# Reordering loads, evictions, squares and products around the two ends of the first layer's stage in an eight-core two-layer kernel

**Profiler page.** How to read it: one execution, slowest core, us unless ns; L and a number is a source line. 1 busy time by engine, 2 the same in 40 slices (tenths; PEclk the granted TensorE clock), 3 DMA queues, 4 the chain that set the end, 5 groups by cost and what they waited for, 6 DMA issues and landing times.

```text
span 835.6 us, 13364 instructions; the slowest of 8 cores (827.5 to 835.6 us)
## 1 busy us (share of the span) xinstructions
PE 750.1 (90%) x4224; PEld 358.0 (43%) x4224; DVE 631.9 (76%) x921; ACT 605.4 (72%) x760; POOL 216.6 (26%) x423
## 2 busy tenths in 40 slices
PE   5577799999999999996995996499999999999994
PEld 4333344544444454542542452244454444544442
DVE  5603999999899998996689455779697979795624
ACT  5435788988998979889675854868777778765444
POOL 3100101000010101200000207138474757572503
PEclk8879999999999999998997998599999999999998
DMA  7993100508050230612696550545353525311112
GB/s 165 239 173 55 74 29 5 197 2 279 24 202 2 63 140 9 256 39 83 117 146 208 141 193 21 202 134 170 127 177 110 193 102 187 116 52 51 49 53 102
DMA packets 31494, 97.90 MB, mean 117 GB/s; under 512 B 2496, under 2 KB 6592, under 8 KB 31424
## 3 DMA queue, kind: packets, MB, share of 16 engines
q1 hardware_dynamic: 23088, 84.46, 29.0%
q0 software_dynamic: 8336, 12.58, 10.2%
HBM read 76.06 MB, written 33.55 MB: 131 GB/s over the span
## 4 chain that ended last, share of the span: by engine, by line
PE 64%; DVE 12%; issue 9%; DMA 6%; ACT 5%; POOL 3%; DVEq 0%; POOLq 0%; ACTq 0%; SPq 0%
PE PS L478 32%; PE PS L448 18%; PE PS L576 10%; DMA w_b<-wi 5%; PE PS L470 3%; DVE gb L998 3%; ACT junk L629 2%; DVE dq L967 2%; DVE bnst L935 1%; PE PS L460 1%; DVE r L954 1%; PE PS L487 1%; POOL tmp L306 1%; DVE tb L990 1%; DMA xin<-x 1%
## 5 line engine op out<-in xcount | busy, mean ns | idle before, releaser
L448 PE MATMUL PS<-xc,w_a 128*128 128x512 bf16 x512 | 119.3, 395 | 20.3 <-ACT ob L694 8.5
L448 PE MATMUL PS<-xc,w_b 128*128 128x512 bf16 x512 | 114.3, 385 | 5.0 <-DMA w_b<-wi 5.0
L576 PE MATMUL PS<-xc,w_a 128*128 128x512 bf16 x512 | 111.8, 379 | 0.9 <-DVE xc L1049 0.9
L478 PE MATMUL PS<-w_c,hb 128*128 128x512 bf16 x512 | 111.9, 379 | 0.0
L448 PEld LDWEIGHTS PS<-xc,w_a 128*128 128x128 bf16 x512 | 51.3, 101 | 87.4 <-issue 32.5
L959 DVE TENSOR_TENSOR_SCAN ub<-r,ub,cap 128x512 f32<-128x512 bf16 x64 | 82.2, 1284 | 7.2 <-DVE r L954 1.2
L317 POOL TENSOR_SCALAR tmp<-mv 128x2 f32<-128x2 f32 x16 | 6.6, 415 | 292.4 <-DVE mv L938 292.4
L998 DVE TENSOR_TENSOR_SCAN gb<-gb,hcar,tb 128x512 f32<-128x512 f32 x64 | 77.0, 1266 | 3.2 <-DVE tb L990 3.2
L448 PEld LDWEIGHTS PS<-xc,w_b 128*128 128x128 bf16 x512 | 50.4, 99 | 65.5 <-issue 8.4
L576 PEld LDWEIGHTS PS<-xc,w_a 128*128 128x128 bf16 x512 | 50.0, 98 | 61.5 <-issue 1.4
L478 PEld LDWEIGHTS PS<-w_c,hb 128*128 128x128 bf16 x512 | 49.6, 98 | 61.5 <-issue 2.5
(11 more groups left out here) (126 smaller groups left out, 1307.9 us busy)
## 6 DMA issues: line engine op xcount, KB each, us to landing
xin<-x SPq DMA_DIRECT2D x44, 512.0 KB, 6.0
qt<-y SPq DMA_DIRECT2D x32, 512.0 KB, 4.6
y<-ob SPq DMA_DIRECT2D x31, 512.0 KB, 3.2
y<-ob SPq DMA_DIRECT2D x7, 2048.0 KB, 10.4
ub<-x SPq DMA_DIRECT2D x12, 512.0 KB, 6.2
gb<-x SPq DMA_DIRECT2D x8, 512.0 KB, 4.8
w_a<-wr POOLq DMA_DIRECT2D x2, 1024.0 KB, 24.5
w_b<-wi POOLq DMA_DIRECT2D x2, 1024.0 KB, 36.3
```

Source lines behind the costliest of these rows:

```text
L448: mm = pe.matmul(bank(m), wsb[name][:, k, m * 128:(m + 1) * 128], xc[:, k, :], start=(k == 0), stop=(k == KC - 1))
L478: mm = pe.matmul(bank(j), act[:, k, s * 128:(s + 1) * 128], rhs(k)[:, half * 512:(half + 1) * 512], start=(k == 0), stop=(k == KC - 1))
L576: mm = pe.matmul(bank(m), wsb["fk"][:, k, m * 128:(m + 1) * 128], xk[:, k, :], start=(k == 0), stop=(k == KC - 1))
```

**Starting point.**

| what | us |
|---|---|
| time, median of 3 runs | 836.9 (836.75 to 871.49) |
| profiled execution, its time | 837.22 |
| profiled execution, span of the slowest core | 835.6 (cores 827.5 to 835.6) |
| TensorE matmul busy | 750.1 |
| VectorE busy | 631.9 |
| ScalarE busy | 605.4 |

**Reference program.**

```python
# x: (8, 4096, 1024)
def layer_a(x):                      # recurrent layer
    xc = causal_depthwise_conv(x)    # 4 taps
    r, i = sigmoid(xc @ Wr.T + br), sigmoid(xc @ Wi.T + bi)
    a = sigmoid(log_a) ** (8 * r)
    b = sqrt(clip(1 - a * a, 1e-6)) * (i * xc)
    log_A = clip(cumsum(log(clip(a, 1e-7))), -80)
    h = exp(log_A) * cumsum(b * exp(-log_A))
    return rmsnorm(h @ out_w.T, norm_w)
def layer_b(x):                      # mu mixes each token with the one before it
    r = sigmoid(mix(x, mu_r) @ W_r.T)
    k = square(relu(mix(x, mu_k) @ W_k.T))
    return r * (k @ W_v.T)
x = x + layernorm(layer_a(layernorm(x)))
x = x + layernorm(layer_b(layernorm(x)))
```

**Change tried.** The load of norm_w, the loads of chunk 2's x and the load of ow wait for the second half of wi. Both exponentials of chunk 0 stand behind the next chunk's evictions of the convolution. In chunk 6 two squares and the evictions of o are placed elsewhere. Chunk 7's o is stored tile by tile, each with a semaphore of its own. Between the layers, mul_q(1) goes behind mul_u and scan_h, square_q(1) behind the sigmoids, square_o(2) between the evictions of o, mul_q(2), square_q(2) and q_scale(2) ahead of what they followed, and ln4_rstd of chunk 0 is split over two passes.

```diff
--- before.py
+++ after.py
@@ -38,6 +38,7 @@
     "vecs", "nwl",
     "lx0", "lx1", "lx2", "lx3",
     "sto",
+    "stl0", "stl1", "stl2", "stl3",
     "lQ0", "lQ1", "lQ2", "lQ3",
     "sty0", "sty1", "sty2", "sty3",
     "w_wr0", "w_wr1", "w_wi0", "w_wi1", "w_ow", "w_fr", "w_fk", "w_fva", "w_fvb",
@@ -228,14 +229,16 @@
 
             def store_o(c):
                 on.wait_ge("oe", SUB * (c + 1))
-                src = ob[:, :, :] if c < LAST else gbt
-                sp.dma_start(rows(y_h, c), src).then_inc(S["sto"], 16)
+                sp.dma_start(rows(y_h, c), ob[:, :, :]).then_inc(S["sto"], 16)
 
             def load_q(c):
                 for s in range(SUB):
                     if c >= 1:
                         on.wait_ge("x2", SUB * (c - 1) + s + 1)
-                    on.wait_ge("sto", 16 * (c + 1))
+                    if c < LAST:
+                        on.wait_ge("sto", 16 * (c + 1))
+                    else:
+                        on.wait_ge("stl%d" % s, 16)
                     sp.dma_start(qt[s][:, :], rows(y_h, c, s)).then_inc(S["lQ%d" % s], 16)
 
             def load_X(c, s):
@@ -247,12 +250,13 @@
             for s in range(SUB):
                 on.wait_ge("ln1", s + 1)
                 load_x(1, s)
-            sp.dma_start(nw[:, :], bass.AP(normw_h, 0, [[0, 128], [1, D]])).then_inc(S["nwl"], 16)
             for c in range(NCH):
                 if c == 0:
+                    on.wait_ge("w_wi1", 16)
                     for s in range(SUB):
                         on.wait_ge("ln1", SUB + s + 1)
                         load_x(2, s)
+                    sp.dma_start(nw[:, :], bass.AP(normw_h, 0, [[0, 128], [1, D]])).then_inc(S["nwl"], 16)
                 if c + 3 < NCH:
                     for s in range(SUB):
                         on.wait_ge("ln1", SUB * (c + 2) + s + 1)
@@ -271,9 +275,11 @@
             for s in range(SUB):
                 load_X(1, s)
             load_q(2)
-            store_o(LAST)
-            on.wait_ge("sto", 16 * NCH)
             for s in range(SUB):
+                on.wait_ge("oe", SUB * LAST + s + 1)
+                sp.dma_start(rows(y_h, LAST, s), gbt[:, s, :]).then_inc(S["stl%d" % s], 16)
+            for s in range(SUB):
+                on.wait_ge("stl%d" % s, 16)
                 load_X(2, s)
             load_q(3)
             for c in range(1, NCH + 1):
@@ -400,7 +406,7 @@
                 if c + 1 < NCH:
                     halo(c + 1)
                 if c == 0:
-                    on.wait_ge("ln1", 2 * SUB)
+                    on.wait_ge("w_wi1", 16)
                     weight("ow", "w_ow")
                 if c + 2 < NCH:
                     ln1_rstd(c + 2, 0)
@@ -421,17 +427,13 @@
                     weight_fv(fvb, 4, "w_fvb")
             ln3_rstd(1)
             for c in range(NCH):
-                if c >= 2:
+                if c >= 1:
                     ln4_rstd(c - 1, tiles(c - 1)[2])
                     ln4_rstd(c - 1, tiles(c - 1)[3])
-                if c == 0:
-                    for s in tiles(0):
-                        ln4_rstd(0, s)
                 if c + 2 < NCH:
                     q_scale(c + 2)
-                if c >= 1:
-                    ln4_rstd(c, tiles(c)[0])
-                    ln4_rstd(c, tiles(c)[1])
+                ln4_rstd(c, tiles(c)[0])
+                ln4_rstd(c, tiles(c)[1])
                 if c + 2 < NCH:
                     ln3_rstd(c + 2)
             ln4_rstd(LAST, 2)
@@ -798,34 +800,34 @@
                             elif c == 5:
                                 square_q(0, s)
                     sig_i(c, m)
-                    if i == 3 and c == 0:
-                        exp_s(0, 0)
-                        exp_g(0, 0)
                 if c == LAST - 1:
                     square_x2(0, 0)
                     square_x2(0, 1)
                 if c < LAST:
-                    for m in order(c + 1):
+                    for i, m in enumerate(order(c + 1)):
+                        if i == 4 and c == LAST - 1:
+                            square_x2(0, 2)
+                            square_x2(0, 3)
                         evict_xc(c + 1, m)
                 first, second = side(c, 0), side(c, 1)
                 to = [j // 2 for j in order(c - 1)[::2]]
                 if c == 0:
+                    exp_s(0, 0)
+                    exp_g(0, 0)
                     exp_s(0, 1)
                     exp_g(0, 1)
                     sqrt(0, 0)
                     sqrt(0, 1)
                 elif c == LAST - 1:
+                    evict_o(c - 1, to[0])
                     exp_s(c, first)
                     exp_g(c, first)
-                    sqrt(c, first)
-                    square_x2(0, 2)
-                    square_x2(0, 3)
-                    evict_o(c - 1, to[0])
                     exp_s(c, second)
                     exp_g(c, second)
+                    evict_o(c - 1, to[1])
+                    sqrt(c, first)
+                    evict_o(c - 1, to[2])
                     sqrt(c, second)
-                    evict_o(c - 1, to[1])
-                    evict_o(c - 1, to[2])
                     evict_o(c - 1, to[3])
                 elif c < LAST:
                     exp_s(c, first)
@@ -858,30 +860,29 @@
                 if c == 0:
                     for h in range(4):
                         relu(0, h)
-                    for s in range(SUB):
-                        square_q(1, s)
                     sig_f(0, 0)
                     cast_h(LAST, side(LAST, 0))
                     sig_f(0, 1)
+                    sig_f(0, 2)
                     cast_h(LAST, side(LAST, 1))
+                    sig_f(0, 3)
+                    for s in range(SUB):
+                        square_q(1, s)
                     for s in range(SUB):
                         square_x2(1, s)
-                    sig_f(0, 2)
-                    sig_f(0, 3)
                     for s in range(SUB):
                         evict_o(LAST, s)
+                        square_o(2, s)
                     for s in range(SUB):
                         evict_t3(1, s)
                     for s in range(SUB):
-                        square_o(2, s)
+                        square_q(2, s)
                     for s in tiles(0):
                         square_v(0, s)
+                    for s in range(SUB):
+                        square_x2(2, s)
                     norm4(0, tiles(0)[0])
                     norm4(0, tiles(0)[1])
-                    for s in range(SUB):
-                        square_q(2, s)
-                    for s in range(SUB):
-                        square_x2(2, s)
                     continue
                 else:
                     if c + 2 < NCH:
@@ -1162,12 +1163,12 @@
                         ln1_norm(c + 2, s)
             mix_r(0)
             halo_f(0)
+            for i in range(2):
+                mul_u(LAST, side(LAST, i))
+            for m in order(LAST):
+                scan_h(LAST, m)
             for s in range(SUB):
                 mul_q(1, s)
-            for i in range(2):
-                mul_u(LAST, side(LAST, i))
-                for m in order(LAST)[4 * i:4 * i + 4]:
-                    scan_h(LAST, m)
 
             for c in range(NCH):
                 if c == 0:
@@ -1177,16 +1178,16 @@
                         square_k(0, hf)
                     for s in range(SUB):
                         norm3(1, s)
+                    for s in range(SUB):
+                        mul_q(2, s)
                     shift_diff(1)
                     mix_k(1)
                     for j in groups(0):
                         evict_v(0, j)
+                    for s in range(SUB):
+                        add_x2(2, s)
                     mix_r(1)
                     halo_f(1)
-                    for s in range(SUB):
-                        mul_q(2, s)
-                    for s in range(SUB):
-                        add_x2(2, s)
                     continue
                 else:
                     ty = tiles(c - 1)
```

**Estimate beforehand.** The prediction took TensorE to bound the kernel, busy 750.1 of 835.6 us. Gains of 12 + 3 + 15 + 3 + 1 = 34 us, less 2 for new waits, gave 805 us, range 795 to 820.

**After the run.** New time over old: 0.9522, so faster.

The changed kernel took 796.2 us (median of 4 runs, 796.03 to 798.4) against 836.8 us before; the ratio is 0.9522 (95% interval 0.9501 to 0.9544), 40.0 us less on 836.8. The profiled execution has a span of 794.5 us on its slowest core (787.5 to 794.5). In some executions the cores of one die show a lower granted clock than the others and the time is longer; the comparisons leave these out.

The account below looks back on a forecast made before the run.

Parts of the forecast that it names:

- The start: Start of the kernel, TensorE waiting for wr and wi: later loads and moved exponentials save 12 us.
- 7.5 us of transfer: At the start: keeping chunk 2's x and normw (2.6 MB) behind wi takes out about 7.5 us.
- 4.2 us of wait: Chunk 0: moving the exponentials behind the evictions removes the convolution's wait of 4.2 us.
- 1.3 us of a table load: Chunk 0: moving the exponentials behind the evictions also removes about 1.3 us of table load.
- The exponentials: Chunk 0's exponentials behind the evictions: removes the convolution's 4.2 us wait and about 1.3 us of table load.
- the rival forecast: Late x and ow loads and squares make new waits of 8 and 12 us; about 832 us, chance of same 0.09.
- Chunk 6: Chunk 6's reordering: may give 1 us.
- The products of chunk 1 behind mul_u: Between the layers: both mul_u first remove 8 of 9.3 us of wait, about 5 come back; 3 us counted.
- the give-back: Between the layers: about 5 us come back through chunk 1's later squares of q and the third normalization.
- Chunk 2's normalization: TensorE's longest wait, 17.7 us: earlier products, squares and q_scale save some 15 us, plus 3 us of avoided low clock.
- The 2 us taken off for new waits: Whole kernel: 2 us subtracted from the summed gain of 34 us for new waits.

**Why the forecast of 805 us was right, and which of its terms were off.**

The forecast was 805 us with a range of 795 to 820 us; measured were 796.2 us, a fall of 40 us where 32 were forecast, and near the low end of the range. The direction and the main mechanism held: waits of TensorE at the start and between the layers became shorter or went away. Three terms were wrong in size: chunk 6 and the start were put too low, chunk 1's products too high.

**Main cause of the outcome.** The kernel is bound by TensorE, and the change took waits out of its path in three places: at the start (loads of wr and wi, 10.1 us, and the convolution behind chunk 0's exponentials, 5.7 us), at chunk 2's normalization (TensorE's wait there fell from 17.7 to 3.2 us, and putting GpSimd's order back alone cost 12.0 us), and in chunk 6 (8.3 us). These four parts, put back one by one, cost 36.1 us; a fifth, chunk 1's products, had cost 2.3 us; some 6 of the 40 us have no run of their own. The engines do nearly the same work as before; ScalarE alone is busy 5.9 us less, mostly by four table loads of 1.28 us.

**The start: forecast 12 us, measured 15.8 us in the trace.** The terms, 7.5 us of transfer, 4.2 us of wait and 1.3 us of a table load, add up to 13 us, and the forecast wrote 12. The reading was right: x of chunk 2 and norm_w stood in the DMA engines' way. The size came from the mean rate of the hardware queue over the kernel, 84.46 MB in 29.0% of the span or some 350 GB/s, which makes 7.5 us for 2.6 MB; putting the loads back cost 10.1 us, and the landing of wi moved by 10.7 us (26.5 against 37.2 us). In the first 58.5 us of the kernel before, the DMA engines were busy 97% of the time and moved 194 GB/s, so the mean over the whole kernel was too fast a rate for this stretch. Whether ow's load, which had been issued at 37 us, before wi had landed, has a share in the difference, no run tells, since all three loads were put back together. The exponentials: forecast 5.5 us (4.2 us of wait and 1.3 us of a table load), measured 5.7 us. No give-back came through VectorE: it had itself stood waiting 7.1 us for the second half's sigmoids, and moved forward with them. The new waits of 8 us that the rival forecast expected of the late loads of x and ow did not come either: chunk 0's product with ow starts 16.0 us earlier, behind a wait of 0.4 us.

**Chunk 6: forecast 1 us, measured 8.3 us by putting it back, 10.8 us of lead in the trace. This is the step that failed.** The forecast looked for TensorE's idle time only at the start and between the layers, and chunk 6 lies in neither. I had seen in the waits of TensorE that it waits 8.5 us in all for evictions of o, and had not asked where. It was nearly all in chunk 6, in two waits of 3.45 and 3.92 us, and 3.5 us more were lost at the lower clock behind them. ScalarE had four table loads, and two squares with a deadline of their own, ahead of the evictions that TensorE needed. Some 6 us come from the order of exponentials, evictions and square roots, some 2 us from the squares.

**The products of chunk 1 behind mul_u: forecast +3 us, measured −2.3 us.** The forecast read the wait of 9.3 us on relu as held up by four products of chunk 1 ahead of mul_u, and that was right: the wait fell by 9.0 us, where 8 were forecast, and the matmuls behind it ran 1.9 us faster at the full clock, 10.9 us together. I put the give-back at 5 us and it was 12.6 us: TensorE waited 6.2 us for chunk 1's normalization, 1.5 us for evictions of o and 1.1 us for VectorE, and most of the rest went in slower matmuls behind them (half of chunk 0's v product took 8.51 us, where it takes 7.07 at the full clock). Later products mean later squares, a later q_scale, and a later normalization. The evictions of o were held up because a square of o, placed between two of them, waited 4.3 us for its load, and that load had been issued at 445.7 us, once VectorE had made the first of its own late sums with x. With only this move undone the kernel took 794.3 us; that it is faster so is likely, not proven.

**Chunk 2's normalization: forecast 15 + 3 us, measured 17.2 us of lead in the trace.** The wait fell from 17.7 to 3.2 us, as forecast. From the k product before it to the v product behind it TensorE waited 19.7 us in all before and 4.1 us after; so 15.6 of the 17.2 us are waits, and only 1.7 us, where 3 were forecast, are matmuls at a higher clock, since those behind the 3.2 us that remain run slow as well. VectorE, idle 9.8 us before the sum with x, no longer stood still there, since GpSimd's q_scale came at 476.3 us, before VectorE was ready for it. Two orders had held it, four ln4_rstd on GpSimd and the late squares on ScalarE: in the kernel before, the squares ended at 517.4 us and the last ln4_rstd at 517.9 us. With GpSimd's old order and the squares early, TensorE still waited 15.8 us.

**The 2 us taken off for new waits** were for the place where 12.6 us of new waits and slow clock appeared instead of the 5 us counted; they were offset by chunk 6. That the total lies within the range owes something to luck: chunk 6 (some 7 to 10 us too little) and the start (4 us too little) stand against chunk 1's products (5 us too much). Had these brought the 3 us forecast, the kernel would have taken some 791 us by an estimate from the measured 796.2 and −2.3 us, below the range.

**Two behaviours of the chip under these readings.** With chunk 2's x and norm_w in flight on the hardware queue, and ow's load begun behind wi's, the loads of wi on GpSimd's queue took 37.2 us, without them 26.5 us. The Trainium skill, "DMA: Bandwidth & Descriptors", section "Queues, rings and completion order", has each DMA engine take turns between the queue rows that have work; the two times fit that, but no run shows the turns themselves. ScalarE's switch from exponential to square root took 1.3 us in the trace (chunk 6 before: table load at 374.45 us, square root at 375.75), 1.28 us of it the table load. The Trainium skill, "ScalarE: Activation LUTs", section "What ACT_TABLE_LOAD costs", has the same 1.28 us for the load but 2.66 us for the whole switch; the measurement decides: in chunk 6 the two loads and the two squares taken away (2.6 + 2.1 us) make up 4.65 of the 4.7 us by which ScalarE came through earlier (17.6 us instead of 22.3).

**What to carry to other kernels.**

When one engine sets the end, list all of its waits with their place and what it ran behind each, not only the longest: 7.4 us of waits in chunk 6 took 10.9 us of TensorE's time with the slower matmuls behind them, about as much as the loads ahead of the weights cost (10.1 us). Where an operation is moved behind others to free one wait, follow its own chain to the next thing the bounding engine needs, for here 9.0 us won at relu came back as 6.2 us at the normalization and more at the evictions. And look at the program order of the least busy engine: GpSimd is busy 29% of the span, and the place of one small group of its instructions held 12 us. An instruction can be held by two orders at once, and then freeing it from one alone brings little: with the squares of chunk 2 early but GpSimd's order old, TensorE's wait was 15.8 us instead of 17.7.

**What the runs showed of the hardware that was not expected.**

GpSimd's operations on 128x1 elements, mostly 0.19 us each, took up to 2.3 us beside some operations of VectorE. With GpSimd's order put back, VectorE was idle from 479 to 492 us, and four ln4_rstd took 3.0 us each. In the changed kernel the second one ran from 481.2 to 488.5 us, 7.3 us, beside VectorE's sums and mixes. The timeline of GpSimd and VectorE, changed kernel:

```profile
477.23 0.19 POOL L312 TENSOR_TENSOR tmp<-tmp 128x1 f32<-128x1 f32 x1
477.46 0.69 DVE L1090 SCALAR_TENSOR_TENSOR ob<-PS,ob 128x512 f32<-128x512 f32 x1
...
481.09 1.28 DVE L1020 SCALAR_TENSOR_TENSOR gb<-qt,kk,gb 128x1024 f32<-128x1024 f32 x1
481.17 1.25 POOL L312 TENSOR_TENSOR tmp<-va 128x1 f32<-128x1 f32 x1
...
485.80 2.30 DVE L1050 TENSOR_TENSOR hb<-hb,ln1F 128x4096 bf16<-128x4096 bf16 x1
485.88 2.27 POOL L312 TENSOR_TENSOR tmp<-tmp,rs 128x1 f32<-128x1 f32 x1
```

The slow ones stand beside a VectorE operation on two large SBUF tiles and last about as long as it does (1.25 us beside 1.28, 2.27 beside 2.30). While VectorE worked on ob and PS, a tile in PSUM (473.8 to 478.8 us), five of these operations of GpSimd took 0.19 us each. The trace of the kernel before has the same, 2.26 us at 504.65 us beside a tensor_tensor of 2.30 us that started at 504.56. This chain of GpSimd stands ahead of ln3_rstd, and so of the 3.2 us that TensorE still waits at chunk 2's normalization. The Trainium skill, "GPSIMD Engine Reference", section "1. Specifications", says that GpSimd shares its SBUF interfaces with VectorE and that VectorE instructions with two SBUF inputs or in a two-port mode contend for them; the traces agree for those with two SBUF inputs, but no run here changed that alone.

What a wait of TensorE cost at the lower clock did not grow with its length, between 3.2 and 9.3 us. In chunk 6 before, 16 matmuls behind a wait of 3.45 us and 48 behind one of 3.92 us ran at a mean granted clock of 0.72 and 0.86, a mix of the levels of 1.2 and 2.4 GHz, and took 3.5 us longer than the 13.98 us that 64 take at the full clock, about 1.7 us behind each wait. Behind the wait of 9.3 us on relu it was 1.9 us (15.83 us for 64), and behind the wait of 3.2 us that is left it was 1.7 us (3.65 us for 32 transposes that otherwise take 1.95). The stretches of the kernel before (us, TensorE busy, weight loads, VectorE, ScalarE, GpSimd, the granted clock, the DMA share and GB/s):

```profile
380.00:386.10 6.10, 5.30 (x16) 1.92 (x16) 3.23 (x5) 6.00 (x5) 1.94 (x7) 0.72 0.00 0
390.00:402.00 12.00, 12.00 (x48) 5.12 (x49) 11.44 (x12) 7.56 (x10) 0.00 (x0) 0.86 0.44 175
```
